# DeepFM on one core: row offsets stored ahead of the weight loads, tile 0's fields gathered by GpSimd

## What was changed

The stores of `hw_index`, `col_index` and `col_keys` are issued ahead of the five parts of W1. The load of all other indices (`rx`, 2457 KB) goes from behind the fifth part of W1 to behind the second. VectorE scales the first two chunks of tile 0 before it waits for that load, not after. In tile 0 of the first body GpSimd gathers fields 36 and 37, and the queues fetch nothing for it. For this the first body is written out as straight code ahead of the loops of the queues and of GpSimd, whose loops then run one time less.

```diff
+GATHERED_FIRST = (0,)
...
-def hw_fields(u, last):
-    return () if last and u in GATHERED_LAST else HW_FIELDS[u]
+def hw_fields(body, u):
+    if isinstance(body, int) and u in (GATHERED_FIRST if body == 0 else GATHERED_LAST):
+        return ()
+    return HW_FIELDS[u]
...
+            def fetch_stage(body, s, of):
+                eng.wait_ge(stage_in[q][s], body * 16 + 16)
+                eng.sem_inc(fetches_begun, 1)
+                for u in range(PER_STAGE * s, PER_STAGE * (s + 1)):
+                    wait_for_room(eng, body, u)
+                    eng.sem_inc(fetches_begun, 1)
+                    load_columns(eng, q, body, u)
+                    if hw_fields(body, u):
+                        fetch_tile(eng, name + of, q, u)
...
             for s in range(STAGES):
                 load_stage(eng, q, 0, s)
-            with eng.Fori(0, BODIES - 1) as i:
+            for s in range(STAGES):
+                fetch_stage(0, s, "_first")
+                load_stage(eng, q, 1, s)
+            with eng.Fori(0, BODIES - 2) as i:
                 for s in range(STAGES):
...
+                    fetch_stage(i + 1, s, "")
+                    load_stage(eng, q, i + 2, s)
             for s in range(STAGES):
...
+                fetch_stage(BODIES - 1, s, "_last")
...
-            for c in range(CHUNKS):
-                sp.dma_start(w1_sb[:, CP * c:CP * (c + 1), 0:H1], w1[:, CP * c:CP * (c + 1), :]).then_inc(w1_in[c], 16)
-            sp.dma_start(rx_sb[:, 2 * F:TILES * F], rx[:, 2 * F:TILES * F]).then_inc(rest_idx_in, 16)
             sp.wait_ge(hw_index_ready, 1)
             sp.dma_start(hw_index.rearrange("b n -> (b n)").rearrange("(p w) -> p w", p=P), hw_offset[:, :]).then_inc(hw_index_out, 16)
             sp.wait_ge(col_keys_ready, 4)
             sp.dma_start(col_index, col_first[:, :]).then_inc(col_keys_out, 16)
             sp.dma_start(col_keys, col_key[:, :, :].rearrange("t k s -> t (k s)")).then_inc(col_keys_out, 16)
+            for c in range(CHUNKS):
+                sp.dma_start(w1_sb[:, CP * c:CP * (c + 1), 0:H1], w1[:, CP * c:CP * (c + 1), :]).then_inc(w1_in[c], 16)
+                if c == 1:
+                    sp.dma_start(rx_sb[:, 2 * F:TILES * F], rx[:, 2 * F:TILES * F]).then_inc(rest_idx_in, 16)
             sp.wait_ge(hw_index_out, 16)
             sp.wait_ge(col_keys_out, 32)
             fetch_bodies(sp, "sp", SP_Q)
...
-            with pool.Fori(0, BODIES - 1) as i:
+            for u in range(BODY):
+                for c in range(CHUNKS):
+                    gather(0, u, c)
+            with pool.Fori(0, BODIES - 2) as i:
                 for u in range(BODY):
                     for c in range(CHUNKS):
...
+                        gather(i + 1, u, c)
...
             dve.wait_ge(setup_step, 8)
+            scale_x(0, 0, 0)
+            scale_x(0, 0, 1)
             dve.wait_ge(rest_idx_in, 16)
...
-            scale_x(0, 0, 0)
-            scale_x(0, 0, 1)
```

More of the change, by code:

```diff
@@ L70, in row_pairs, with hw_skipped @@
     return CP if c < CHUNKS - 1 else CP - 1
-def hw_fields(u, last):
-    return () if last and u in GATHERED_LAST else HW_FIELDS[u]
+def hw_fields(body, u):
+    if isinstance(body, int) and u in (GATHERED_FIRST if body == 0 else GATHERED_LAST):
+        return ()
+    return HW_FIELDS[u]
+def hw_skipped(body, u):
+    skipped = u in GATHERED_FIRST
+    return len(HW_FIELDS[u]) * (int(skipped) + int(len(hw_fields(body, u)) == 0 and not (skipped and body == 0)))
 def stage_at(u):
@@ L247, in load_stage, with row_at, wait_for_room @@
             eng.dma_start(stage[q][s], hw_index[bass.ds(body, 1), at:at + STAGE_ROWS]).then_inc(stage_in[q][s], 16)
+        def row_at(u, f):
+            return rows[:, u % 2, f // 2, f % 2 * EW:(f % 2 + 1) * EW]
+        def wait_for_room(eng, body, u):
+            eng.wait_ge(gather_ready, body * (BODY * CHUNKS) + (u + 1) * CHUNKS)
         def load_columns(eng, q, body, u):
@@ L275, in fetch_bodies @@
         def fetch_bodies(eng, name, q):
+            def fetch_stage(body, s, of):
[3 more added lines that the diff above has]
+                    wait_for_room(eng, body, u)
+                    eng.sem_inc(fetches_begun, 1)
+                    load_columns(eng, q, body, u)
+                    if hw_fields(body, u):
+                        fetch_tile(eng, name + of, q, u)
             for s in range(STAGES):
                 load_stage(eng, q, 0, s)
-            with eng.Fori(0, BODIES - 1) as i:
+            for s in range(STAGES):
+                fetch_stage(0, s, "_first")
+                load_stage(eng, q, 1, s)
+            with eng.Fori(0, BODIES - 2) as i:
                 for s in range(STAGES):
[L282 to L290, removed]
-            for s in range(STAGES):
[L292 to L297, removed]
+                    fetch_stage(i + 1, s, "")
+                    load_stage(eng, q, i + 2, s)
+            for s in range(STAGES):
+                fetch_stage(BODIES - 1, s, "_last")
         block = ctx.enter_context(nc.Block())
@@ L328, in _, with gather @@
         def _(pool):
-            def gather(u, c, last=False):
+            def gather(body, u, c):
                 slot = u % 2
                 landed = last_rows_in[u] if c == CHUNKS - 1 else rows_in[slot][c]
+                pool.wait_ge(gather_ready, body * (BODY * CHUNKS) + (u * CHUNKS + c + 1))
+                pool.sem_inc(gathers_begun, 1)
                 for f in fields_of(c):
-                    if f in hw_fields(u, last):
+                    if f in hw_fields(body, u):
                         continue
                     pool.indirect_dma_start(
-                        rows[:, slot, f // 2, f % 2 * EW:(f % 2 + 1) * EW], None, table,
+                        row_at(u, f), None, table,
                         bass.IndirectOffsetOnAxis(ap=index[:, slot, f:f + 1], axis=0),
                     ).then_inc(landed, 16)
-            with pool.Fori(0, BODIES - 1) as i:
+            for u in range(BODY):
+                for c in range(CHUNKS):
+                    gather(0, u, c)
+            with pool.Fori(0, BODIES - 2) as i:
                 for u in range(BODY):
                     for c in range(CHUNKS):
-                        pool.wait_ge(gather_ready, i * (BODY * CHUNKS) + (u * CHUNKS + c + 1))
-                        pool.sem_inc(gathers_begun, 1)
-                        gather(u, c)
+                        gather(i + 1, u, c)
             for u in range(BODY):
                 for c in range(CHUNKS):
-                    pool.wait_ge(gather_ready, (BODIES - 1) * (BODY * CHUNKS) + (u * CHUNKS + c + 1))
-                    gather(u, c, last=True)
+                    gather(BODIES - 1, u, c)
         @block.tensor
@@ L359, in transpose_rows @@
                 if c == CHUNKS - 1:
[L360 to L364, removed]
+                    fetched, more = hw_fields(body, u), hw_skipped(body, u)
+                    if fetched:
+                        passes = body if u in GATHERED_FIRST else body + 1
+                        pe.wait_ge(hw_rows_in[u], passes * (16 * P * len(fetched)))
+                    pe.wait_ge(last_rows_in[u], (body + 1) * (16 * (len(fields_of(c)) - len(HW_FIELDS[u]))) + 16 * more)
                 else:
```

## The program it belongs to

```python
idx = x + OFFSETS[None, :]
sv = sigmoid(sparse_var * 15.0); sv = where(sv > 0.001, sv, 0.0)
embed_x = emb_table[idx] * sv                                   # (B, 39, 64)
trans = einsum('bfi,foi->bfo', embed_x, Wt) + bt
sum_f = trans.sum(axis=1)
fm = 0.5 * sum(sum_f * sum_f - (trans * trans).sum(axis=1))
lin = lin_table[idx].sum(axis=1) + lin_bias
h = embed_x.reshape(B, -1)
for W, b, g, be in layers:                                      # 3 layers of 400
    h = relu((h @ W + b) * (BN_INV * g) + be)
return sigmoid(lin + fm + h @ Wout + bout)
```

## Baseline

| what | us |
|---|---|
| median of 3 runs (lowest, highest) | 5918.52 (5917.18, 5922.95) |
| the profiled execution's own time | 5927.43 |
| its span | 5925.6 |
| PE / DVE / POOL busy | 4074.8 / 3222.4 / 4420.8 |
| GpSimd gathers (line 335) | 4660, mean 949 ns |
| first gather starts | 4.17 |
| row fetches of the two queues (line 272) | 13056 each |
| DMA engines' share in the first slice / the others | 0.5 / 0.2 |
| mean granted TensorE clock | 0.838 |

### Its profile

One profiled execution on the slowest core, in us unless ns is written; L12 is line 12 of the kernel. 1 busy time (PEld: TensorE's weight loads), 2 busy tenths in 40 slices (PEclk: granted clock), 3 DMA queues, 4 the chain that ended last, 5 costly groups with the idle time before them and its releaser, 6 DMA issues.

```text
span 5925.6 us, 123201 instructions
## 1 busy us (share of the span) xinstructions
PE 4074.8 (69%) x16396; PEld 2570.9 (43%) x16396; DVE 3222.4 (54%) x22821; ACT 1.9 (0%) x3; POOL 4420.8 (75%) x4664
## 2 busy tenths in 40 slices
PE   3766686666766666766766767667667666676668
PEld 2544454444444444444444444444444444444445
DVE  2655565555655555555555555555555555555556
ACT  0000000000000000000000000000000000000000
POOL 6777777777777777777777777777777777777775
PEclk7888898888888888888888888888888888888889
DMA  5222222222222222222222222222222222222221
GB/s 157 30 33 32 31 33 33 32 32 32 33 32 32 32 33 33 32 32 33 32 32 33 32 32 32 33 32 32 32 33 32 32 32 32 33 32 32 32 32 22
DMA packets 228132, 207.91 MB, mean 35 GB/s; under 512 B 130228, under 2 KB 152084, under 8 KB 226772
## 3 DMA queue, kind: packets, MB, share of 16 engines
q0 software_dynamic: 149120, 155.38, 14.7%
q1 hardware_dynamic: 49088, 29.58, 5.7%
q10 hardware_dynamic: 28948, 13.74, 4.4%
HBM read 197.90 MB, written 0.39 MB: 33 GB/s over the span
## 4 chain that ended last, share of the span: by engine, by line
SPq 31%; ACTq 27%; issue 14%; DMA 11%; PE 8%; DVE 6%; DVEq 2%; ACT 0%
SPq L272 24%; ACTq L272 21%; DMA rows<-hw_table 10%; SPq L267 6%; ACTq L267 6%; PE h_ps L388 4%; DVE col_rows L521 3%; PE y_ps L405 2%; DVEq L518 2%; PE x_ps L370 1%; PE q_ps L390 1%; DVE q_ps L551 1%; DVE y_ps L588 1%; DVE y_ps L590 1%; DMA col_keys<-col_key 0%
## 5 line engine op out<-in xcount | busy, mean ns | idle before, releaser
L335 POOL DMA_INDIRECT rows<-table,index x4660 | 4420.6, 949 | 1455.8 <-issue 1402.1
L388 PE MATMUL h_ps<-w_sb,xT 128*128 128x465 f32 x5120 | 2628.3, 597 | 23.1 <-DVE xT L508 23.1
L521 DVE COPY col_rows<-col_sb 128x4 uint8 x16384 | 1338.0, 197 | 444.1 <-issue 427.4
L390 PEld LDWEIGHTS q_ps<-wt_sb,xT 128*128 128x128 f32 x5120 | 1033.8, 202 | 1148.8 <-issue 1148.8
L370 PE MATMUL x_ps<-const_sb,rows 128*128 128x128 f32 x2432 | 429.8, 303 | 1475.9 <-DMA rows<-hw_table 1470.6
L508 DVE TENSOR_TENSOR xT<-x_ps,gate_sb 128x512 f32<-128x512 f32 (+1 forms) x640 | 424.7, 664 | 1687.8 <-PE x_ps L370 1685.5
L390 PE MATMUL q_ps<-wt_sb,xT 128*128 128x128 f32 x5120 | 1027.2, 284 | 7.9 <-issue 7.9
L370 PEld LDWEIGHTS x_ps<-const_sb,rows 128*128 128x128 f32 x2432 | 329.2, 156 | 1582.3 <-DMA rows<-hw_table 1247.1
L388 PEld LDWEIGHTS h_ps<-w_sb,xT 128*128 128x128 f32 x5120 | 848.8, 208 | 27.1 <-issue 22.3
L405 PE MATMUL y_ps<-w_sb,hT 100*128 100x400 f32 x2048 | 734.2, 501 | 3.0 <-DVE hT L605 2.9
L551 DVE SCALAR_TENSOR_TENSOR q_ps<-q_ps,rows 128x512 f32<-128x512 f32 (+1 forms) x640 | 441.0, 689 | 154.3 <-PE q_ps L390 146.2
(11 more groups left out here) (83 smaller groups left out, 838.9 us busy)
## 6 DMA issues: line engine op xcount, KB each, us to landing
rows<-hw_table ACTq DMA_DIRECT2D x13056, 0.3 KB
rows<-hw_table SPq DMA_DIRECT2D x13056, 0.3 KB
rows<-table,index POOLq DMA_INDIRECT x4660, 3.4
keys<-col_keys SPq DMA_DIRECT2D x128, 128.0 KB
col_sb<-col_table ACTq DMA_DIRECT2D x1, 6500.0 KB, 36.2
w_sb<-w SPq DMA_DIRECT2D x5, 928.0 KB, 39.8
rx_sb<-rx SPq DMA_DIRECT2D x1, 2457.0 KB, 42.1
col_stage<-col_index SPq DMA_DIRECT2D x128, 0.5 KB
```

Of the source, the lines that this page charges most:

```text
L335: pool.indirect_dma_start(rows[:, slot, f // 2, f % 2 * EW:(f % 2 + 1) * EW], None, table, bass.IndirectOffsetOnAxis(ap=index[:, slot, f:f ...
L388: nc.tensor.matmul(h_ps[slot][:, 0:H2], xT[:, buf, j, :], w1_sb[:, k, :], start=(k == 0), stop=(k == PAIRS - 1))
L390: last = nc.tensor.matmul(q_ps[buf][:, j, :], xT[:, buf, j, :], wt_sb[:, k, :], start=True, stop=True)
L521: last = nc.vector.tensor_copy(col_rows[:, s:s + 1].bitcast(U8), col_bytes[:, bass.ds(first - COL_BASE, WORD)])
```

## Forecast, written ahead of the run

The queues' fetch chain bounds the kernel and moves up 50 us; GpSimd can move up only 25, its last gather at 5851 plus 25 to 30 allowing 5876 to 5881. A gain of 42 us gives 5877, range 5866 to 5898.

## Measured

The edit saved 0.76% of the run time.

| | before | after |
|---|---|---|
| median of 4 runs, us (lowest, highest) | 5918.52 (5917.18, 5922.95) | 5874.34 (5871.57, 5877.65) |
| ratio, 95% interval | | 0.9924 [0.9907, 0.9941] |
| span of the profiled execution, us | 5925.6 | 5871.3 |
| tile 1's fetch begins (SyncE's column load of tile 1) | 121.4 | 66.2 |
| tile 124's fetched rows have landed | 5786.5 | 5723.0 |

The kernel is 44.2 us faster. The profiled execution of the kernel before took 5927.43 us, 8.9 more than its median, and that of the changed kernel 5873.11 us, 1.2 less than its median; so times read from the two profiles lie some 10 us further apart than the medians do.

The account below looks back on a forecast made before the run.

Parts of the forecast that it names:

- The queues' chain moves up by 50 us: Start of the two queues' fetching: without tile 0's 52 us, tile 1's fetch starts at about 68 us instead of 121.
- The two queues' lists can't be read much before 66 us, since their loads queue behind the weights: Setup: the queues' list loads still queue behind the weights, so tile 1's fetch can't start before about 68 us.
- GpSimd's last gather can move up only by 25 us, 28 of stalls less 2.5 for two added gathers: End of GpSimd's gathers: true stalls of about 28 us less 2.5 added; last gather ends at 5851 instead of 5877.
- the forecast span: End of the kernel: GpSimd's last gather at 5851 us plus 25 to 30 us behind it allows 5876 to 5881 us.
- GpSimd as the limit that binds next, not as part of the old time: Whole kernel: the queues end the old span; GpSimd, saturated apart from its stalls, limits how far the end moves up.
- GpSimd mostly still doesn't bind, at tile 124: Tile 124: GpSimd's gathers were done 52 us ahead of the fetched rows; 25 of this lead go.
- 25 to 30 us behind the last gather, for its landing, the last chunk and two layers: End of the kernel: an estimated 25 to 30 us of landing and computing follow GpSimd's last gather at 5851 us.
- The way to a slower kernel: SyncE fetches later behind W1 parts, GpSimd's 28 us of stalls return elsewhere, two gathers remain: 5921 us; slower 0.01.
- The shorter wait for the indices and the earlier stores: Kernel start: the 22.4 us wait for the indices shrinks; before, the queues' lists waited for a store landing at 66.8 us.

## Looking back

### Why the prediction was right, and which of its terms was off

The forecast was 5877 us and a gain of 42 us; measured were 5874.3 us and 44.2.

**Main cause.** Before the change the two DMA queues, which fetch fields 36 and 37 row by row, set the end, and they began tile 1's fetch only at 121.4 us because tile 0 took them 52 us (69 to 121). With GpSimd gathering those fields of tile 0 they begin at 66.2 us, and the whole chain behind moves up with them, until GpSimd, which has gathers to do all the time, becomes the limit. With tile 0's fields gathered by GpSimd and every store and load in its old place, the kernel took 5873.5 us, ratio 0.9919: all of the gain. With the reordering and without those gathers it took 5915.5 us, ratio 0.9987. Both had the first body as straight code; its share was not measured apart, but with the reordering it comes to 6.6 us.

**The queues' chain moves up by 50 us: right, slightly low.** Tile 1's fetch began 55 us earlier (121.4 to 66.2). The rows of tile 124, the last that the queues fetch, landed 63 us earlier (5786.5 to 5723.0), but some 8 us of that seem to lie in the profiled execution of the kernel before, which was 9 us above its median: with that kernel and only GpSimd started late they landed at 5778.5 us. When both queues were held in the changed kernel until 96 us, it took 21.2 us more than the kernel with tile 0's gathers and the old order, for 24 to 26 us of later first rows, and GpSimd's last gather stayed in its place. So the time follows the queues' start nearly one for one, down to about 70 us; below that, 3 and 11 us of lead on the two queues changed nothing.

**The two queues' lists can't be read much before 66 us, since their loads queue behind the weights: right for SyncE, not for ScalarE.** The offsets are stored early now, but SyncE's load of the staged list took 22.67 us behind the weights and landed at 64.9 us. ScalarE read its list at 56.7 us and began its rows at 59 us and not at 70. That lead bought nothing, as the old order reached the same time.

**GpSimd's last gather can move up only by 25 us, 28 of stalls less 2.5 for two added gathers: these terms right, the sum still 9 us short.** The stalls of the kernel before add up to 28.6 us (10.0, 14.2 and 3.2 us and four short ones, each without the common gap of 0.3 us), and all of them went. Less 2.5 us for the two added gathers that makes 26 us, but the last gather ended 34.5 us earlier, at 5842.3 us and not at the 5851 forecast. The other 8 us lie in the gathers themselves, whose cost the forecast held fixed: over 4662 of them the busy time fell by 7 us (949 to 947 ns each) and the gaps by 1 us. This made the forecast span (5876 to 5881 us) too long by 5 to 10 us against 5871.3. Why a gather costs 1.5 ns less is not settled.

**GpSimd as the limit that binds next, not as part of the old time: right.** In the kernel before, a GpSimd that started 11.3 us later left the time where it was (ratio 0.9998 [0.9989, 1.0008]). The changed kernel with the same wait took 5888.8 us, 14.5 us more than without it. The prediction also said that GpSimd mostly still doesn't bind, at tile 124; its time rests on GpSimd's limit all the same, and the runs bear out the limit: at the end GpSimd binds, and TensorE waited for gathered rows 216 times, where it had waited once.

**25 to 30 us behind the last gather, for its landing, the last chunk and two layers: the size right, the path not quite.** It was 29.0 us. Before it was 48.7, because the last tiles were then late by the fetched rows and not by the gathered ones. But the last gather is not what the end waits for: the chain goes through the last tile's first chunk, whose last gather starts 38 us before the last one ends, and 65 us of computing follow it. The rows of the last gather were transposed at 5843.9 us, and VectorE took them up only at 5846.45, when it had done its column work.

**The way to a slower kernel** (SyncE held up by slowly issuing weight loads, and GpSimd's stalls coming back elsewhere) did not happen: SyncE was through with its setup loads and stores at 42.1 us, 3 us earlier than before (45.1), and GpSimd's longest wait was 0.3 us.

**The shorter wait for the indices and the earlier stores** are real (22.40 to 0.16 us; ScalarE's first row at 59 and not at 70 us). With the straight first body they were worth 6.6 us in a kernel whose queues still fetched tile 0, but nothing beside the gathers. They shorten the stream that is then no longer the last.

### What to carry to other kernels

When two streams feed the same tiles, read for each the time at which it hands over its last data and what is left behind that; the stream whose last data plus what is left behind them comes out latest sets the end, even if the other is never idle. Work moved from the late stream to the other gains until the two meet, at full rate, so estimate the meeting point first: here the queues began 55 us earlier, and GpSimd let 44 of that through. Two changes that help the same stream don't add beyond that point; time each alone. And a stream that never waits can have 1% of the chain: look for its longest wait before you rule it out.

### What the runs showed of the hardware that was not expected

The cost of one indirect gather is not quite fixed: 949 ns before, 947 in the changed kernel, and 4413.5 to 4419.7 us in sum over kernels with the same 4662 gathers. That spread of 6.2 us, 1.3 ns for a gather, is nearly what the reordering was worth without tile 0's gathers.

TensorE's busy time rose from 4074.8 to 4272.8 us with the same 16396 matmuls, although its mean granted clock rose from 0.838 to 0.862 of full speed: the matmuls of line 407 took 623 ns each in place of 597. The traces show how both can be. At the upper of the clock's two levels (2.4 GHz) one of these matmuls took 556 ns before and 557 after, at the lower (1.2 GHz) 934 and 931; but 903 of the 5120 began at the lower level, where 554 had. The clock was lower for less time in sum, 1626 and not 1923 us, but in more and shorter stretches, 226 of 7.2 us and not 142 of 13.5. TensorE's waits for rows changed likewise, from 80 in 1476 us to 288 in 1362 us. With both queues late in the changed kernel it had 80 such waits again, and the matmuls took 595 ns; that the cut-up waits are the cause is argued from this and not tested by itself. No loss of time by it shows: 29.0 us pass from the last gather to the end, and 29.9 with the old order, where the matmuls took 604 ns.
